# A three-layer feature-crossing kernel: the first layer's fifth chunk as two fp32r passes, one split chunk instead of two in the second layer's mixed group

## The chip, the cores and the metric

The kernel runs on the 8 cores of one Trainium2 chip. Each core takes 64 of the 512 samples and runs the same program. The metric is the device time of the slowest core in microseconds (us).

## What is computed

Three layers of a feature-crossing network. Every layer multiplies each row of its input `h` with each row of `x0` (32 rows), mixes the products with a weight, adds a bias and applies a ReLU; half of the output rows go on, the other half are summed over the last axis.

```
def _cin(x0, Ws, bs):                       # x0: (batch, 32, 64)
    h = x0
    for i in range(3):
        Wk = Ws[i].reshape(128, H, 32)      # H = 32, 64, 64
        xk = relu(einsum('bhd,bmd,ohm->bod', h, x0, Wk) + bs[i][None, :, None])
        if i != 2:
            outs.append(xk[:, :64]); h = xk[:, 64:]
        else:
            outs.append(xk)
    return concatenate([o.sum(axis=-1) for o in outs], axis=1)
```

In the first layer `h` is `x0` itself, so the product of rows h and m is that of m and h.

## The kernel before

A core's 64 samples of 64 columns are cut into 8 tiles of 512 columns. A group `(t, layer, q)` is tile t, layer index 0, 1 or 2, and a quarter q of the products. A chunk is 128 products of rows (partitions) by 512 columns; a group has four. Layer index 0 has one group of four chunks and a fifth chunk by itself (the "narrow" one, L711 to L713 on TensorE, L373 to L388 on VectorE); layer indices 1 and 2 have four groups each. The fifth chunk holds the pairs of rows that lie 4, 12, 20 and 28 apart (mod 32), so each pair twice.

The steps of a group: ScalarE copies an operand into a bank of `HP` (PSUM, two banks, L524). VectorE multiplies it with rows of the table `X` (L371 into a slot of `ZS`, L355 into `ZP`). For a split group ScalarE then converts the product to fp32r (`high`, L538, into `ZH`), GpSimd or VectorE forms the residual (`low`, L494 and L397, into `ZL`), and TensorE runs three fp32r passes per chunk: high part by high weights (L696), high part by low weights (L700), residual by high weights (L707). A plain chunk is one fp32 matmul, which shows as two matmul instructions (L686, and L713 for the fifth chunk). A group of kind "mixed" (q = 2 of layer indices 1 and 2, from tile 1 on) has plain chunks first and then `PARTS[layer]` split ones: two in layer index 1, one in layer index 2.

The order is written out by hand on each engine. `GROUPS` gives TensorE's order, which in the main loop over i = 1 to 6 is the four groups of (i,1), then (i+1,0,0), then the four groups of (i-1,2). VectorE (L415 to L457), ScalarE (L609 to L661) and SyncE (loads, L263 to L302) have their own lists; GpSimd takes the residuals of `POOL_NO` in the order of `GROUPS`. Engines work in order, so an instruction that waits holds all behind it. The waits that matter here:

- `split_low` on TensorE waits for the residual (`wait_low`); after a first-layer group ScalarE's `relu(i+1,0)` waits for it, and the copies for (i+1,1) wait for that ReLU.
- `copy_operand` waits until the use of the same `HP` bank two uses earlier is over; for a first-layer use that is `narrow_ready` (L503).
- `relu3(i-2)` on ScalarE, ahead of `high(i,1,3)`, waits for the last group of (i-2,2).
- Residuals have 3 slots, high parts and products 4 each.

At the start TensorE makes the products' operands for tiles 0 and 1 by matmuls with a 0/1 matrix `CH` (`choose`, L665, 32 rows each), VectorE adds `W1T` to the weights of chunks 1 to 3 (`sum_w1`, L306), and tile 0 runs with plain chunks throughout. In the last tile the groups of layer indices 1 and 2 go in the order q = 0, 1, 3, 2.

Of the kernel before, what the change touches and what calls it, by code (L numbers as in the profile page):

```python
# [19 lines left out]
BATCH, M, D = 512, 32, 64  # L20
B = BATCH // CORES
HID, OUT = 64, 128
T = 512
# [6 lines left out]
Q = 4  # L30
ROWS = 128 + XC
MIXED = 2
PARTS = {1: 2, 2: 1}
WARM, WARM_COLUMNS = (6, 2, 1), 128
# [8 lines left out]
def x_rows():  # L43

    n = np.arange(ROWS)
    return (n % BLK + XC * (n // BLK)) % M


def row_choice():

    return (np.arange(128)[:, None] % M == x_rows()[None, :]).astype(np.float32)


def shift_rows():

    p = np.arange(128)[:, None]
    return p % BLK, x_rows()[p + np.arange(XC)[None, :]]

# [94 lines left out]
def cin_kernel(nc, xrows, xdup, choice, w1, w1t, w2, w3, bias, out):  # L153
# [4 lines left out]
    with ctx:  # L158
# [10 lines left out]
        bias_sb = sb("bias_sb", [128, 3])  # L169
        CH = sb("CH", [128, ROWS])  # L170
        S12 = sb("S12", [128, B + BT])
        S3 = sb("S3", [128, B])
        sb("unused", [128, 200])
        ZS = sb("ZS", [128, PSLOTS, G, T])
# [7 lines left out]
        R12 = sb("R12", [128, T])  # L182
        W1, W1T = sb("W1", [128, G + 1, OUT]), sb("W1T", [128, G - 1, OUT])
        W1H, W1L = sb("W1H", [128, G, OUT], f32r), sb("W1L", [128, G, OUT], f32r)
        WF = {n: sb(f"WF{n}", [128, G * Q - NP[n], OUT]) for n in (1, 2)}
# [24 lines left out]
        operand_copied = sem("operand_copied")  # L210
        narrow_ready, narrow_used = sem("narrow_ready"), sem("narrow_used")
        product_ready, vector_ready = sem("product_ready"), sem("vector_ready")
        plain_used = sem("plain_used")
# [25 lines left out]
        def _(sp):  # L239
            def load_x(t):  # L240
                src = bass.AP(xrows.tensor, t * ROWS * T, [[T, 128], [1, XC * T]])
                to = X[:, t % XSLOTS, :, :].rearrange("p j t -> p (j t)")
                sp.dma_start(to, src).then_inc(x_loaded[t % XSLOTS], 16)

            def load_x_part(t, first, end, landed):
                src = bass.AP(xrows.tensor, (t * ROWS + first) * T, [[T, 128], [1, (end - first) * T]])
                to = X[:, t, first:end, :].rearrange("p j t -> p (j t)")
                sp.dma_start(to, src).then_inc(landed, 16)
# [56 lines left out]
        def _(dve):  # L305
            def sum_w1():  # L306

                dve.wait_ge(w1_loaded, 16)
                dve.wait_ge(w1t_loaded, 16)
                w = W1[:, 1:G, :]  # L310
                nc.vector.tensor_tensor(w, w, W1T[:, :, :], ALU.add).then_inc(w1_summed, 1)
# [61 lines left out]
            def narrow(t):  # L373

                u = USE_NO[t, 0, 0]
                if t:
                    dve.wait_ge(narrow_used, t)
                if t == HEADS - 1:
                    dve.wait_ge(x_loaded[t], 16)
                if t == HEADS - 1:  # L380
                    dve.wait_ge(x_loaded[t], 16)
                if t < PICKED:
                    dve.wait_ge(chosen, (G + 1) * (t + 1))
                    nc.vector.tensor_tensor(ZN[:, :], XD1 if t else XD[:, :], HP[t][:, :],
                                            ALU.mult).then_inc(narrow_ready, 1)
                    return
                nc.vector.tensor_tensor(ZN[:, :], HP[u % BANKS][:, :], X[:, t % XSLOTS, G, :],
                                        ALU.mult).then_inc(narrow_ready, 1)  # L388

            def low(t, layer, q):  # L390
# [27 lines left out]
            product(0, 1, 0)  # L418
            product(0, 1, 1)
            sum12(0)  # L420
            product(0, 1, 2)
# [17 lines left out]
            product(t, 1, 1)  # L439
            low(t, 1, 0)  # L440
            product(t, 1, 3)
            product(t, 1, 2)
            product(t - 1, 2, 0)
            product(t - 1, 2, 1)
            product(t - 1, 2, 2)
            low(t - 1, 2, 0)
            product(t - 1, 2, 3)
            product(t, 2, 0)
            sum12(t)
            product(t, 2, 1)  # L450
            low(t, 2, 0)
            product(t, 2, 3)
            low(t, 2, 3)
            product(t, 2, 2)
            low(t, 2, 2)
            sum12(t + 1)
            sum3(t)  # L457

        @block.gpsimd
        def _(pool):  # L460
# [17 lines left out]
            pool.wait_ge(w1_high, 1)  # L478
            nc.gpsimd.tensor_tensor(W1L[:, :, :], W1[:, 0:G, :], W1H[:, :, :], ALU.subtract).then_inc(w1_low, 1)
            pool.wait_ge(w1_low, 1)  # L480
# [17 lines left out]
        def _(act):  # L498
            def wait_use(u):

                t, layer, lay = USES[u]
                if layer == 0:
                    act.wait_ge(narrow_ready, t + 1)  # L503
                elif LAST_OF[USES[u]] in VECTOR_NO:
                    act.wait_ge(vector_ready, VECTOR_NO[LAST_OF[USES[u]]] + 1)
                else:
                    act.wait_ge(product_ready, SLOT_NO[LAST_OF[USES[u]]] + 1)
# [18 lines left out]
            def high(t, layer, q):  # L526
                g = t, layer, q
                n, c = SPLIT_NO[g], slice(split_chunks(*g).start, G)
                if n >= HSLOTS:
                    act.wait_ge(high_used, n - HSLOTS + 1)  # L530
                    wait_low(act, SPLITS[n - HSLOTS])
                if kind(*g) == "vector":
                    act.wait_ge(vector_ready, VECTOR_NO[g] + 1)
                    src = ZP[:, c, :]
                else:
                    act.wait_ge(product_ready, SLOT_NO[g] + 1)
                    src = ZS[:, SLOT_NO[g] % PSLOTS, c, :]
# [63 lines left out]
            def high_w1():  # L601
                act.wait_ge(w1_summed, 1)
                nc.scalar.activation(W1H[:, :, :], W1[:, 0:G, :], ACT.Copy).then_inc(w1_high, 1)

# [11 lines left out]
            for i in range(1, TILES - 1):  # L616
                copy_operand(i, 1, 1)
                high(i, 1, 0)
                high(i, 1, 1)
                copy_operand(i + 1, 0, 0)  # L620
                high(i, 1, 2)
                if i == 1:
# [7 lines left out]
                if i == 1:  # L630
                    high_weights(2)
                high(i - 1, 2, 0)
# [9 lines left out]
            high(t, 1, 0)  # L642
            high(t, 1, 1)
            copy_operand(t - 1, 2, 0)
            high(t, 1, 3)
            copy_operand(t - 1, 2, 1)
            high(t, 1, 2)
            high(t - 1, 2, 0)
            relu3(t - 2)
            high(t - 1, 2, 1)  # L650
            hidden_rows(t, 1)
            high(t - 1, 2, 2)
            high(t - 1, 2, 3)
            high(t, 2, 0)
            copy_operand(t, 2, 1)
            output_rows(t, 1)
            high(t, 2, 1)
            high(t, 2, 3)
            high(t, 2, 2)
            relu3(t - 1)  # L660
            relu3(t)  # L661

        @block.tensor
        def _(pe):
            def choose(x, t, chunks=range(HEAD)):  # L665

                for c in chunks:
                    rows, to = slice(BLK * (c % NB), BLK * (c % NB) + BLK), ZP[:, c, :] if c < G else HP[t][:, :]
                    nc.tensor.matmul(to, CH[rows, c:c + 128], x[rows, :], start=True, stop=True).then_inc(chosen, 1)  # L669

            def plain(g, acc, w, chunks, first, end=False):
# [3 lines left out]
                for n, c in enumerate(chunks):  # L675
# [3 lines left out]
                    if g == (0, 0, 0) and c == 1:  # L679
                        keep_warm(WARM[2])  # L680
                        narrow(0, acc, False)
                        pe.wait_ge(w1_summed, 1)
                        pe.wait_ge(xd1_loaded, 16)
# [129 lines left out]
```

## Time and profile before

| | us |
|---|---|
| median of the runs before | 239.79 |
| lowest of the runs before | 238.00 |
| profiled execution, device time | 238.31 |
| profiled execution, span of its slowest core (first to last instruction) | 236.5 |
| spans of the 8 cores | 235.3 to 236.5 |

The profile is that of one execution, on the slowest core. Its times count from the first instruction of the span; 1.81 us of the device time lie outside it. A row of a timeline gives the start, the duration from the first to the last of the merged instructions, the engine, the line of the kernel, the operation and what it writes and reads; in brackets stands the idle time of the engine just before it and who ended that. Matmuls overlap: a row's duration is longer than the distance to the next start, and it is the distance that adds up.

### The profile page before, as it was taken

What the parts mean: (1) busy time and instruction counts of PE and PEld (TensorE: products, weight loads), DVE (VectorE), ACT (ScalarE), POOL (GpSimd) and SP (SyncE); (2) the same over time, 40 slices, a digit from 0 to 9 for tenths busy, and PEclk for the clock granted to TensorE, in tenths of its full rate; (3) what the DMA queues carried; (4) which work ended last, traced back from release to release, by engine and by line L of the source; (5) the groups of instructions that cost most, each with busy time, mean ns of one, the idle gap of its engine ahead of it and who ended that gap; (6) DMA issues with size and microseconds to landing.
All of it is one profiled execution on the core that took longest, in us unless ns stands there. A gap on an engine that the chain in (4) does not pass through costs nothing.

```text
span 236.5 us, 2540 instructions; the slowest of 8 cores (235.3 to 236.5 us)
## 1 busy us (share of the span) xinstructions
PE 229.0 (97%) x852; PEld 158.1 (67%) x852; DVE 207.7 (88%) x113; ACT 178.8 (76%) x268; POOL 196.1 (83%) x64
## 2 busy tenths in 40 slices
PE   7999999999999999999999899999999999999994
PEld 5434447656877768767777668768677668776871
DVE  0659999999999799997999799997999889999681
ACT  0336397699889898789888798789897895889432
POOL 1115929998999999998999999999999999979900
PEclk9999999999999999999999999999999999999999
DMA  6899997216850393025900387012000210001000
GB/s 118 259 268 347 341 291 242 54 47 158 269 197 0 89 252 147 0 46 139 305 2 0 80 186 224 0 26 65 0 0 0 55 35 4 0 0 44 0 3 13
DMA packets 6814, 25.48 MB, mean 108 GB/s; under 512 B 1552, under 2 KB 2064, under 8 KB 5392
## 3 DMA queue, kind: packets, MB, share of 16 engines
q1 hardware_dynamic: 6800, 25.31, 37.3%
q8 instruction: 7, 0.11, 0.2%
q14 instruction: 7, 0.06, 0.1%
HBM read 21.57 MB, written 0.07 MB: 91 GB/s over the span
## 4 chain that ended last, share of the span: by engine, by line
POOL 41%; PE 25%; issue 21%; ACT 12%; DVE 0%; ACTq 0%; POOLq 0%
POOL ZL L494 37%; PE ACC L707 7%; ACT ZH L538 7%; PE ACC L686 6%; PE ACC L696 3%; PE ACC L700 3%; POOL H L469 2%; PE ACC L760 2%; POOL WL L474 2%; ACT HP L524 2%; ACT H L572 1%; PE ZP L669 1%; PE ACC L713 1%; PE HP L669 1%; ACT WH L607 1%
## 5 line engine op out<-in xcount | busy, mean ns | idle before, releaser
L494 POOL TENSOR_TENSOR ZL<-ZS,ZH 128x2048 fp32r<-128x2048 f32 (+2 forms) x48 | 181.5, 3813 | 9.9 <-ACT ZH L538 9.0
L371 DVE TENSOR_TENSOR ZS<-HP,X 128x2048 f32<-128x2048 f32 x53 | 119.2, 2281 | 2.5 <-ACT HP L524 2.1
L538 ACT ACTIVATE ZH<-ZS 128x2048 fp32r<-128x2048 f32 (+2 forms) x49 | 76.8, 1582 | 10.2 <-DVE ZS L371 9.8
L696 PE MATMUL ACC<-ZH,WH 128*128 128x512 f32 x202 | 62.5, 423 | 0.0
L707 PE MATMUL ACC<-ZL,WH 128*128 128x512 f32 x202 | 56.0, 391 | 0.5 <-POOL ZL L494 0.5
L700 PE MATMUL ACC<-ZH,WL 128*128 128x512 f32 x202 | 55.6, 390 | 0.0
L696 PEld LDWEIGHTS ACC<-ZH,WH 128*128 128x128 f32 x202 | 37.9, 188 | 13.7 <-issue 4.8
L700 PEld LDWEIGHTS ACC<-ZH,WL 128*128 128x128 f32 x202 | 37.9, 188 | 9.7 <-issue 1.9
L707 PEld LDWEIGHTS ACC<-ZL,WH 128*128 128x128 f32 x202 | 37.7, 188 | 9.4 <-POOL ZL L494 1.5
L355 DVE TENSOR_TENSOR ZP<-HP,X 128x2048 f32<-128x2048 f32 x16 | 36.7, 2292 | 6.8 <-ACT HP L524 6.7
L397 DVE TENSOR_TENSOR ZL<-ZP,ZH 128x2048 fp32r<-128x2048 f32 x16 | 36.5, 2284 | 2.5 <-ACT ZH L538 2.5
L538 ACT ACTIVATE ZH<-ZP 128x2048 fp32r<-128x2048 f32 x16 | 30.0, 1875 | 11.2 <-DVE ZP L355 11.2
L686 PE MATMUL ACC<-ZS,WF 128*128 128x512 f32 x80 | 36.9, 591 | 0.0
L686 PEld LDWEIGHTS ACC<-ZS,WF 128*128 128x128 f32 x80 | 15.1, 189 | 13.2 <-issue 12.0
L524 ACT ACTIVATE HP<-H 128x512 f32<-128x512 f32 x30 | 17.6, 588 | 6.7 <-POOL H L469 6.3
L597 ACT ACTIVATE ACC<-ACC,bias_sb 128x64 f32<-128x64 f32 x56 | 16.3, 299 | 4.4 <-PE ACC L707 4.4
L569 ACT ACTIVATE H<-ACC,bias_sb 64x512 f32<-64x512 f32 x16 | 10.9, 683 | 5.5 <-PE ACC L707 4.8
L686 PE MATMUL ACC<-ZS,X 128*128 128x512 f32 x28 | 12.3, 592 | 0.0
L597 ACT ACTIVATION_READ_ACCUMULATOR ACC<-ACC,bias_sb 128x1 f32 x56 | 12.2, 219 | 0.0
L686 PE MATMUL ACC<-ZS,W 128*128 128x512 f32 x24 | 12.1, 640 | 0.0
L581 ACT ACTIVATE R<-ACC,bias_sb 64x512 f32<-64x512 f32 x16 | 10.9, 684 | 0.4
L469 POOL COPY H<-H 32x512 f32<-32x512 f32 x8 | 4.9, 609 | 6.0 <-ACT H L569 5.6
(46 smaller groups left out, 117.8 us busy)
## 6 DMA issues: line engine op xcount, KB each, us to landing
X<-in_xrows SPq DMA_DIRECT2D x4, 2048.0 KB, 11.3
X<-in_xrows SPq DMA_DIRECT2D x6, 1024.0 KB, 13.2
XD<-in_xdup SPq DMA_DIRECT2D x7, 256.0 KB, 5.2
H<-H SPq DMA_DIRECT2D x14, 128.0 KB, 2.3
H<-H SPq DMA_DIRECT2D x28, 64.0 KB, 2.1
X<-in_xrows SPq DMA_DIRECT2D x1, 1280.0 KB, 20.3
X<-in_w SPq DMA_DIRECT2D x1, 896.0 KB, 13.8
X<-in_w SPq DMA_DIRECT2D x1, 832.0 KB, 23.2
```

Source lines behind the costliest of these rows:

```text
L355: nc.vector.tensor_tensor(ZP[:, :, :], h, x, ALU.mult).then_inc(vector_ready, 1)
L371: nc.vector.tensor_tensor(ZS[:, m % PSLOTS, :, :], h, x, ALU.mult).then_inc(product_ready, 1)
L397: nc.vector.tensor_tensor(ZL[:, n % LSLOTS, c, :], z[:, c, :], ZH[:, n % HSLOTS, c, :], ALU.subtract).then_inc(low_by_dve, 1)
L494: nc.gpsimd.tensor_tensor(ZL[:, n % LSLOTS, c, :], ZS[:, m % PSLOTS, c, :], ZH[:, n % HSLOTS, c, :], ALU.subtract).then_inc(low_by_pool, 1)
L524: nc.scalar.activation(HP[u % BANKS][:, :], src, ACT.Copy).then_inc(operand_copied, 1)
L538: nc.scalar.activation(ZH[:, n % HSLOTS, c, :], src, ACT.Copy).then_inc(high_ready, 1)
L569: nc.scalar.activation(H[layer][hid, 0, :], acc[hid, :], ACT.Relu, bias=b[hid, :]).then_inc(hidden_done[layer], 1)
L597: last = nc.scalar.activation(acc[:, row], acc[:, row], ACT.Relu, bias=b, accum_out=S3[:, BT * t + n:BT * t + n + 1])
L686: last = nc.tensor.matmul(acc, w[n], ZS[:, m % PSLOTS, c, :], start=(first and n == 0), stop=(end and c == G - 1))
L696: nc.tensor.matmul(acc, wh[:, k, :], ZH[:, n % HSLOTS, c, :], start=(first and k == 0), stop=False)
L700: last = nc.tensor.matmul(acc, wl[:, k, :], ZH[:, n % HSLOTS, c, :], start=False, stop=False)
L707: last = nc.tensor.matmul(acc, wh[:, k, :], ZL[:, n % LSLOTS, c, :], start=False, stop=(end and k == len(chunks) - 1))
```

## The change

- The shift table gets a run of 40 rows per block of 32 partitions instead of one run of 136, so that the fifth chunk's partitions 64 to 127 hold the same pairs as partitions 0 to 63, in another order of the factors. The loads of `X` read it with new strides; `CH` grows from 136 to 256 columns.
- The fifth chunk's weights are now summed with their transposed ones like those of chunks 1 to 3 (`W1T` of four chunks, placed in `H[0]`), and split into high and low parts.
- Tiles 2 to 7: VectorE writes the fifth chunk's product back into its `HP` bank; ScalarE converts it to fp32r into `NA` (`high_narrow`); VectorE replaces rows 64 to 127 of `NA` by the residual (`low_narrow`). TensorE runs one pass of 128 rows with the high weights (high part and residual together) and one of 64 rows with the low weights. Tiles 0 and 1 keep an fp32 matmul, of 64 rows.
- The next copy into that `HP` bank waits for `low_narrow` instead of `narrow`.
- `PARTS[1]` goes from 2 to 1: in the mixed groups of layer index 1 three chunks are plain and one is split; the pieces of `w2` move accordingly.
- Order: `sum12` moves behind the first two products of (i-1,2); `high(i,1,2)` moves ahead of `copy_operand(i+1,0,0)`; the last tile's lists are rearranged.

The diff, cut to its core:

```diff
-ROWS = 128 + XC
+RUN = BLK + XC
+ROWS = NB * RUN
+HALF = 128 // 2
-PARTS = {1: 2, 2: 1}
+PARTS = {1: 1, 2: 1}
...
-        CH = sb("CH", [128, ROWS])
+        CH = sb("CH", [128, 256])
...
-        W1, W1T = sb("W1", [128, G + 1, OUT]), sb("W1T", [128, G - 1, OUT])
-        W1H, W1L = sb("W1H", [128, G, OUT], f32r), sb("W1L", [128, G, OUT], f32r)
+        W1 = sb("W1", [128, G + 1, OUT])
+        W1T = H[0][:, 1, :].rearrange("p (c o) -> p c o", o=OUT)
+        W1H, W1L = sb("W1H", [128, G + 1, OUT], f32r), sb("W1L", [128, G + 1, OUT], f32r)
+        NA = sb("NA", [128, T], f32r)
...
-                src = bass.AP(xrows.tensor, t * ROWS * T, [[T, 128], [1, XC * T]])
+                src = bass.AP(xrows.tensor, t * ROWS * T, [[RUN * T, NB], [T, BLK], [1, XC * T]])
...
             def narrow(t):
 
                 u = USE_NO[t, 0, 0]
-                if t:
+                if t == 1:
                     dve.wait_ge(narrow_used, t)
...
-                nc.vector.tensor_tensor(ZN[:, :], HP[u % BANKS][:, :], X[:, t % XSLOTS, G, :],
+                dve.wait_ge(product_ready, SLOT_NO[t, 0, 0] + 1)
+                nc.vector.tensor_tensor(HP[u % BANKS][:, :], HP[u % BANKS][:, :], X[:, t % XSLOTS, G, :],
                                         ALU.mult).then_inc(narrow_ready, 1)
+
+            def low_narrow(t):
+
+                dve.wait_ge(narrow_high, t - PICKED + 1)
+                rows, bank = slice(HALF, 128), HP[USE_NO[t, 0, 0] % BANKS]
+                nc.vector.tensor_tensor(NA[rows, :], bank[rows, :], NA[rows, :], ALU.subtract).then_inc(narrow_low, 1)
...
                 product(i + 1, 0, 0)
                 narrow(i + 1)
-                sum12(i)
                 product(i - 1, 2, 0)
                 product(i - 1, 2, 1)
+                low_narrow(i + 1)
+                sum12(i)
                 low(i - 1, 2, 0)
...
                 if layer == 0:
-                    act.wait_ge(narrow_ready, t + 1)
+                    if t < PICKED:
+                        act.wait_ge(narrow_ready, t + 1)
+                    else:
+                        act.wait_ge(narrow_low, t - PICKED + 1)
...
+            def high_narrow(t):
+
+                act.wait_ge(narrow_ready, t + 1)
+                act.wait_ge(narrow_used, t)
+                nc.scalar.activation(NA[:, :], HP[USE_NO[t, 0, 0] % BANKS][:, :], ACT.Copy).then_inc(narrow_high, 1)
...
                 high(i, 1, 1)
+                high(i, 1, 2)
                 copy_operand(i + 1, 0, 0)
-                high(i, 1, 2)
...
                 copy_operand(i - 1, 2, 0)
+                if i == 1:
+                    high_weights(2)
+                high_narrow(i + 1)
                 if i > 1:
                     high(i + 1, 0, 0)
...
             def narrow(t, acc, end):
-                pe.wait_ge(narrow_ready, t + 1)
-                nc.tensor.matmul(acc, W1[:, G, :], ZN[:, :], start=False, stop=end).then_inc(narrow_used, 1)
+                if t < PICKED:
+                    pe.wait_ge(narrow_ready, t + 1)
+                    nc.tensor.matmul(acc, W1[0:HALF, G, :], ZN[0:HALF, :], start=False, stop=end).then_inc(narrow_used, 1)
+                    return
+                pe.wait_ge(narrow_low, t - PICKED + 1)
+                nc.tensor.matmul(acc, W1H[:, G, :], NA[:, :], start=False, stop=False)
+                nc.tensor.matmul(acc, W1L[0:HALF, G, :], NA[0:HALF, :], start=False, stop=end).then_inc(narrow_used, 1)
```

## Rows read from the trace of the kernel before

**Rows 1.** The page: busy time of each engine; GB/s in 40 slices.
```profile
PE 229.0 (97%) x852; PEld 158.1 (67%) x852; DVE 207.7 (88%) x113; ACT 178.8 (76%) x268; POOL 196.1 (83%) x64
...
GB/s 118 259 268 347 341 291 242 54 47 158 269 197 0 89 252 147 0 46 139 305 2 0 80 186 224 0 26 65 0 0 0 55 35 4 0 0 44 0 3 13
```

**Rows 2.** The chain that ended last: start, duration, what (whole span).
```profile
18.07 0.61 POOL H L469
18.74 0.62 POOL H L469
...
77.15 1.21 PE ACC L707 x4
...
185.84 1.21 PE ACC L707 x4
```

**Rows 3.** Timeline of TensorE around two round starts: start, duration, what [idle before].
```profile
75.84 1.02 PE L713 MATMUL ACC<-ZN,W 128*128 128x512 f32 x2
...
102.73 1.02 PE L713 MATMUL ACC<-ZN,W 128*128 128x512 f32 x2
104.25 1.19 PE L707 MATMUL ACC<-ZL,W1H 128*128 128x512 f32 x4 [0.50 <-POOL ZL L494]
105.28 1.08 PE L696 MATMUL ACC<-ZH,WH 128*128 128x512 f32 x4
...
108.03 1.07 PE L696 MATMUL ACC<-ZH,WH 128*128 128x512 f32 x4
```

**Rows 4.** Timeline of TensorE, tile 2's first-layer group with plain chunks.
```profile
45.76 1.19 PE L707 MATMUL ACC<-ZL,WH 128*128 128x512 f32 x4 [0.21 <-POOL ZL L494]
46.79 3.60 PE L686 MATMUL ACC<-ZS,W 128*128 128x512 f32 x8
50.23 1.02 PE L713 MATMUL ACC<-ZN,W 128*128 128x512 f32 x2
51.17 1.20 PE L696 MATMUL ACC<-ZH,WH 128*128 128x512 f32 x4
```

**Rows 5.** Groups by form: line, engine, operation, shapes, count | busy us, mean ns.
```profile
L494 POOL TENSOR_TENSOR ZL<-ZS,ZH 128x2048 fp32r<-128x2048 f32 x34 | 156.2, 4619 | 9.2 <-ACT ZH L538 8.4 <-PE ACC L707 0.8
L494 POOL TENSOR_TENSOR ZL<-ZS,ZH 128x1024 fp32r<-128x1024 f32 x7 | 16.9, 2413 | 0.0
L494 POOL TENSOR_TENSOR ZL<-ZS,ZH 128x512 fp32r<-128x512 f32 x7 | 9.1, 1303 | 0.6 <-ACT ZH L538 0.6
...
L407 DVE TENSOR_REDUCE S<-R 64x8 f32<-64x512 f32 x2 | 1.4, 676 | 0.0
...
L538 ACT ACTIVATE ZH<-ZS 128x1024 fp32r<-128x1024 f32 x7 | 7.3, 1045 | 0.0
L538 ACT ACTIVATE ZH<-ZS 128x512 fp32r<-128x512 f32 x8 | 5.0, 623 | 4.7 <-DVE ZS L371 4.7
```

**Rows 6.** Timeline of VectorE in one round.
```profile
108.10 2.30 DVE L355 TENSOR_TENSOR ZP<-HP,X 128x2048 f32<-128x2048 f32 x1 [1.19 <-ACT HP L524]
...
121.30 0.68 DVE L387 TENSOR_TENSOR ZN<-HP,X 128x512 f32<-128x512 f32 x1
...
129.52 4.49 DVE L371 TENSOR_TENSOR ZS<-HP,X 128x2048 f32<-128x2048 f32 x2 [0.35 <-ACT HP L524]
135.51 2.30 DVE L355 TENSOR_TENSOR ZP<-HP,X 128x2048 f32<-128x2048 f32 x1 [1.50 <-ACT HP L524]
```

**Rows 7.** Timeline of ScalarE in that round: the conversion of (i,1,3).
```profile
119.30 1.93 ACT L538 ACTIVATE ZH<-ZS 128x2048 fp32r<-128x2048 f32 x1
```

**Rows 8.** Timeline of TensorE at the start: 32-row matmuls between 128-row ones.
```profile
15.80 1.12 PE L669 MATMUL HP<-H,CH 32*128 32x512 f32 x2
16.85 3.70 PE L686 MATMUL ACC<-ZS,W 128*128 128x512 f32 x8
```

**Rows 9.** Timeline of VectorE at the start.
```profile
20.36 2.29 DVE L371 TENSOR_TENSOR ZS<-HP,X 128x2048 f32<-128x2048 f32 x1 [0.38 <-DMA X<-in_xrows]
```

**Rows 10.** Timeline of TensorE in the last tile.
```profile
206.00 1.20 PE L707 MATMUL ACC<-ZL,WH 128*128 128x512 f32 x4 [0.26 <-POOL ZL L494]
```

More of the change, by code:

```diff
@@ L45, in x_rows @@
     n = np.arange(ROWS)
-    return (n % BLK + XC * (n // BLK)) % M
+    return (n % RUN + XC * (n // RUN)) % M
 def row_choice():
-    return (np.arange(128)[:, None] % M == x_rows()[None, :]).astype(np.float32)
+    p, x = np.arange(128)[:, None], shift_rows()[1].T
+    return (p % M == np.concatenate([x[p[:, 0] // BLK], x[[G] * 128]], axis=1)).astype(np.float32)
 def shift_rows():
     p = np.arange(128)[:, None]
-    return p % BLK, x_rows()[p + np.arange(XC)[None, :]]
+    return p % BLK, x_rows()[RUN * (p // BLK) + p % BLK + np.arange(XC)[None, :]]
 def in_order():
@@ L169, in cin_kernel @@
         bias_sb = sb("bias_sb", [128, 3])
-        CH = sb("CH", [128, ROWS])
+        CH = sb("CH", [128, 256])
         S12 = sb("S12", [128, B + BT])
         S3 = sb("S3", [128, B])
-        sb("unused", [128, 200])
+        sb("unused", [128, 80])
         ZS = sb("ZS", [128, PSLOTS, G, T])
@@ L211, in cin_kernel @@
         narrow_ready, narrow_used = sem("narrow_ready"), sem("narrow_used")
+        narrow_high, narrow_low = sem("narrow_high"), sem("narrow_low")
         product_ready, vector_ready = sem("product_ready"), sem("vector_ready")
@@ L245, in load_x_part @@
             def load_x_part(t, first, end, landed):
-                src = bass.AP(xrows.tensor, (t * ROWS + first) * T, [[T, 128], [1, (end - first) * T]])
+                src = bass.AP(xrows.tensor, (t * ROWS + first) * T, [[RUN * T, NB], [T, BLK], [1, (end - first) * T]])
                 to = X[:, t, first:end, :].rearrange("p j t -> p (j t)")
@@ L309, in sum_w1 @@
                 dve.wait_ge(w1t_loaded, 16)
-                w = W1[:, 1:G, :]
+                w = W1[:, 1:G + 1, :]
                 nc.vector.tensor_tensor(w, w, W1T[:, :, :], ALU.add).then_inc(w1_summed, 1)
@@ L375, in narrow @@
                 u = USE_NO[t, 0, 0]
-                if t:
+                if t == 1:
                     dve.wait_ge(narrow_used, t)
-                if t == HEADS - 1:
-                    dve.wait_ge(x_loaded[t], 16)
                 if t == HEADS - 1:
@@ L419, in _ @@
             product(0, 1, 1)
+            product(0, 1, 2)
             sum12(0)
-            product(0, 1, 2)
             product(0, 1, 3)
@@ L439, in _ @@
             product(t, 1, 1)
+            product(t, 1, 3)
             low(t, 1, 0)
-            product(t, 1, 3)
             product(t, 1, 2)
@@ L445, in _ @@
             product(t - 1, 2, 2)
+            product(t - 1, 2, 3)
             low(t - 1, 2, 0)
-            product(t - 1, 2, 3)
+            sum12(t)
             product(t, 2, 0)
-            sum12(t)
             product(t, 2, 1)
@@ L452, in _ @@
             product(t, 2, 3)
+            product(t, 2, 2)
             low(t, 2, 3)
-            product(t, 2, 2)
+            sum12(t + 1)
             low(t, 2, 2)
-            sum12(t + 1)
             sum3(t)
@@ L478, in _ @@
             pool.wait_ge(w1_high, 1)
-            nc.gpsimd.tensor_tensor(W1L[:, :, :], W1[:, 0:G, :], W1H[:, :, :], ALU.subtract).then_inc(w1_low, 1)
+            nc.gpsimd.tensor_tensor(W1L[:, :, :], W1[:, :, :], W1H[:, :, :], ALU.subtract).then_inc(w1_low, 1)
             pool.wait_ge(w1_low, 1)
@@ L602, in high_w1 @@
                 act.wait_ge(w1_summed, 1)
-                nc.scalar.activation(W1H[:, :, :], W1[:, 0:G, :], ACT.Copy).then_inc(w1_high, 1)
+                nc.scalar.activation(W1H[:, :, :], W1[:, :, :], ACT.Copy).then_inc(w1_high, 1)
             def high_weights(layer):
@@ L627, in _ @@
                 copy_operand(i - 1, 2, 0)
+                if i == 1:
+                    high_weights(2)
+                high_narrow(i + 1)
                 if i > 1:
                     high(i + 1, 0, 0)
-                if i == 1:
-                    high_weights(2)
                 high(i - 1, 2, 0)
@@ L643, in _ @@
             high(t, 1, 1)
+            high(t, 1, 3)
             copy_operand(t - 1, 2, 0)
-            high(t, 1, 3)
+            relu3(t - 2)
+            high(t, 1, 2)
             copy_operand(t - 1, 2, 1)
-            high(t, 1, 2)
             high(t - 1, 2, 0)
-            relu3(t - 2)
             high(t - 1, 2, 1)
+            high(t - 1, 2, 2)
             hidden_rows(t, 1)
-            high(t - 1, 2, 2)
+            output_rows(t, 1)
             high(t - 1, 2, 3)
@@ L655, in _ @@
             copy_operand(t, 2, 1)
-            output_rows(t, 1)
             high(t, 2, 1)
             high(t, 2, 3)
+            relu3(t - 1)
             high(t, 2, 2)
-            relu3(t - 1)
             relu3(t)
@@ L667, in choose @@
                 for c in chunks:
+                    n = 128 * (c // NB)
                     rows, to = slice(BLK * (c % NB), BLK * (c % NB) + BLK), ZP[:, c, :] if c < G else HP[t][:, :]
-                    nc.tensor.matmul(to, CH[rows, c:c + 128], x[rows, :], start=True, stop=True).then_inc(chosen, 1)
+                    nc.tensor.matmul(to, CH[rows, n:n + 128], x[rows, :], start=True, stop=True).then_inc(chosen, 1)
             def plain(g, acc, w, chunks, first, end=False):
@@ L680, in plain @@
                         keep_warm(WARM[2])
+                        pe.wait_ge(w1_summed, 1)
                         narrow(0, acc, False)
-                        pe.wait_ge(w1_summed, 1)
                         pe.wait_ge(xd1_loaded, 16)
@@ L784 @@
     w1 = w[:, hrow, xrow[:, :G + 1]].transpose(1, 2, 0)
-    w1t = w[:, xrow[:, 1:G], hrow].transpose(1, 2, 0)
+    w1t = w[:, xrow[:, 1:G + 1], hrow].transpose(1, 2, 0)
     upper_first = np.r_[HID:OUT, 0:HID]
```

## Prediction

> **What bounds the kernel now.** I read four views. First the busy times: TensorE 97%, VectorE 88%, GpSimd 83%, ScalarE 76% [rows 1]. The share of TensorE is inflated, since a matmul's row is longer than the distance to the next one; nothing is decided by it. Then the chain that ended last: it repeats. I call "round" the stretch between two starts of `split_low` of a first-layer group (t,0,0), where TensorE takes up the residual that GpSimd has just written. The first start is 77.15, the second 104.25, the fifth 185.84: four rounds in 108.69, 27.17 each [rows 2, 3]. Third, TensorE's own timeline: before each start it stands still. The fifth chunk (L713) needs 0.86; it starts at 75.84 and 102.73, so TensorE is free at 76.70 and 103.59 and goes on only at 77.15 and 104.25, released by GpSimd [rows 2, 3]. So its own work is 103.59 - 77.15 = 26.44 per round, and some 0.7 of 27.17 is a wait for GpSimd. Last, VectorE's timeline: it goes from 108.10 to 135.51 with only two waits, 0.35 and 1.50, both for an operand copied by ScalarE [rows 6]. Each wait also breaks an overlap of 0.08, so its own work is 27.41 - 0.43 - 1.58 = 25.4. Three engines thus lie within 2 us of the round, and removing one bound meets the next soon.
>
> **TensorE.** Twelve fp32r passes take 105.28 to 108.03, so 0.23 each [rows 3]; eight fp32 instructions take 46.79 to 50.23, so a plain chunk (two of them) costs 0.86 [rows 4].
> - Mixed group of layer index 1: one chunk goes from three fp32r passes (0.69) to one plain chunk (0.86): +0.17, for tiles 1 to 7.
> - Fifth chunk of tiles 2 to 7: one plain chunk (0.86) becomes two fp32r passes (0.46): -0.40. But the second pass uses 64 rows only. No row shows that; the nearest is the 32-row pick of `HP`, whose two instructions start at 15.80 and give way at 16.85: 1.05 where two 128-row instructions take 0.86, so 0.19 for going to the other row size and back [rows 8]. Bounds: 0 (the new pass is one short one, perhaps covered) and 0.38 (twice the row). I take 0.19, the nearest row. The fifth chunk then saves 0.21, and with the mixed group a round of TensorE changes by -0.04 (bounds -0.23 and +0.15).
>
> The Trainium skill (TensorEngine Tiling (Array Packing), Key Properties) says that changing the tiling mode, not just the tile, drains TensorE; the 1.05 against 0.86 agrees [rows 8]. It speaks against the second pass, and with it the round stays near 26.4, without it 26.2.
>
> - Tiles 0 and 1 keep fp32 but with 64 rows: three switches more, 3 x 0.09 = +0.27 before layer index 1.
>
> **GpSimd.** The mixed residual shrinks from 1024 to 512 columns: 2.41 to 1.30, -1.11 per round [rows 5]. That is more than TensorE's wait, so GpSimd stops being what ends the round: what remains is when ScalarE hands it (i,1,3). That conversion starts at 119.30, 15.05 after the round start, and takes 1.93 [rows 7]; it follows VectorE's product and `relu3`, neither of which moves within the round. With two residuals of 4.6 behind it [rows 5] and about 0.1 of handover the next round starts 26.3 after this one.
>
> **VectorE.** Added per round: `low_narrow`, 64x512. Half the partitions buy nothing (a 64-partition sum of 512 columns takes 0.68 [rows 5], the 128-partition product of the fifth chunk 0.68, of which 0.60 to the next start, by the same overlap of 0.08 [rows 6]), so +0.60, bounds 0.60 and 0.69. `narrow` now waits for the product just before it on the same engine. No VectorE row has that; GpSimd's copies that wait for each other leave 0.06 between them [rows 2], where VectorE overlaps by 0.08, so +0.14; upper bound a wait for another engine, 0.35 + 0.08 = 0.43 [rows 6]. It also writes PSUM in place of SBUF, which costs nothing for a product (2.30 into `ZP`, 4.49 for two into `ZS` [rows 6]). Behind it are queued the products of layer index 2, and ScalarE's conversions of them. Sum 25.4 + 0.74 = 26.1. The 0.35 wait should vanish: `sum12` and `low_narrow` now stand ahead of the product that waited for ScalarE's copy. At 26.1 VectorE stays under the round, by 0.3 only.
>
> **ScalarE.** Added: `high_narrow`, 128x512, 0.62 by the nearest row; removed: half of a 1024-column conversion, 1.05 - 0.62 = 0.42 [rows 5]. The sum is small, the place is not: it stands ahead of the conversion of (i+1,0,0) and waits for `narrow`, which in the round from 104.25 starts at 121.30, now 0.14 later [rows 6], and ends at 122.1. `high_narrow` then ends at 122.7 and the conversion, 1.9 long as in [rows 7], at 124.6. GpSimd will want it one residual after taking (i,1,3), at 121.3 + 4.6 = 125.9: 1.3 of cover. Without it each us late would lengthen each round by one. `low_narrow` follows `narrow` and two products of 2.2 and ends near 127.1. TensorE comes to the fifth chunk near 130.0 (104.25 + 26.44 - 0.86 + 0.17), and ScalarE wants the `HP` bank for the copy that released VectorE at 129.52 [rows 6], so after 128: both are covered.
>
> **Loads.** The choice matrix grows by 60 KB, `w1t` by 64 KB, the first piece of `w2` shrinks by 64 KB; the table's strides change, not the bytes per partition. VectorE's product at 20.36 waited 0.38 for the table [rows 9]; 60 KB ahead of it take 0.22 at the 268 GB/s that the page shows in its third slice [rows 1]: +0.2 for VectorE. TensorE is busy with plain chunks of tile 0 meanwhile and does not feel it.
>
> **The sum.**
> 1. Up to the round start at 77.15. TensorE is through the fifth chunk of tile 2 at 50.23 + 0.86 = 51.09 [rows 4]. New: +0.27, +0.17, -0.21, and its stand before 45.76, for GpSimd, goes (0.21 shown, 0.38 with the overlap of 0.16 that full flow has); so 50.95. The next group (0,2,0) also waits for ScalarE's output rows of tile 1, which come 0.2 earlier (two products no longer behind `sum12`, 0.6, less 0.14 and 0.2), so it starts at 50.95 instead of 51.17. From there to 76.70 it worked 25.53; now 25.5, which gives 76.45 for 77.15: -0.7.
> 2. Four rounds: 26.4 each (TensorE 26.4, handover to GpSimd 26.3, VectorE 26.1) against 27.17: -3.1.
> 3. From 185.84 on there is no first-layer work: +0.17 for the last mixed group. The wait at 206.00 (0.26 shown, 0.42 with the overlap) [rows 10] stays, as the residual that ends it comes before the mixed one.
>
> Together -3.6. The profiled execution took 238.31 (span 236.5 plus 1.81 around it): 234.7. The median shown, 239.79, is 0.6% above the profiled execution; runs like the median would end near 236.2, which the range holds.
>
> **Rivals.**
> - A, the forecast: TensorE becomes gapless within the rounds, 234.7; with the switch between 0.1 and 0.38, 233.9 to 236. For it: the waits to be won are some 0.7 a round, and GpSimd gains 1.11. Chance 0.63.
> - B, the switch costs nothing and the handover waits vanish too. All TensorE waits named here, about 0.7 at each of five round starts, 0.38 and 0.42 [rows 3, 4, 10], and -1.2 of its work (6 x -0.40 + 7 x 0.17) make -5.5: 232.8 is the floor. Over 2% is below 233.5, so it needs almost all of that. Against it: the 26.3 of the handover. 232.8 to 233.9, chance 0.13.
> - C, the relief of GpSimd is hidden: VectorE takes over. With 0.43 for the self-wait, 0.69 for `low_narrow` and the 0.43 for the copy still there, it needs 25.4 + 1.55 = 26.95: the four rounds give 0.9 and the start perhaps 0.5, so about 237; if the change does nothing at all in the rounds, 238.3 + 0.2. For it: only 0.3 of margin. Against: what it waits for in ScalarE comes earlier. 236 to 238.5, chance 0.18.
> - D, slower: ScalarE, which works in order, stands for `narrow` ahead of the conversion of (i+1,0,0). It decides once that conversion ends more than 1.3 late, and past 2.1 late (1.3 plus the 0.8 that a round gains) a round is longer than before. Over 2% (4.8 us in some five rounds) needs 3 us late. Against it: `narrow` runs at 121.30 already [rows 6], so ScalarE stands well under 1, not 3. 239 to 244, chance 0.06.
>
> About 2% is what a measurement of this kernel can tell from no change. Faster by more: most of B, 0.12. Slower by more: most of D, 0.05. The rest, 0.83, is within 2%. The range takes A, the lower half of C and nearly all of B: 233.3 to 237.6. A's own range is 233.9 to 236.
>
> **What would show it.** Round starts 26.4 apart, with no wait for GpSimd before them (A); the second L713-like pass and the one after it at 0.3 rather than 0.23 (the switch); GpSimd idle near 1 us per round, in front of (i,1,3), released by ScalarE (handover); VectorE without its 0.35 wait (against C); ScalarE's stand before `high_narrow` well under 1 (against D). It is wrong if a round starts more than 26.8 after the last one, or if the wait reappears at another group's residual or at the fifth chunk.

## The result, and the profile after

The forecast was 234.7 us. The changed kernel takes 316.28 us (median; 315.83 to 316.97) against 239.72 for the kernel before: ratio 1.322 (95% interval 1.317 to 1.327). Times and ratios from here on leave out the slow runs, which lie over 1.5% above the fastest of their kernel or have one die at a lower granted clock (one of 272.16 stands in the median of 239.79 given above), except on the first chip of the experiments, where nearly all are slow. The profiled execution took 316.72, its slowest core spans 314.9, the others 302.7 to 312.6. The change is slower by a third, and no range or rival came near it.

The page after: busy times, DMA share in tenths, GB/s in 40 slices.

```profile
PE 244.1 (78%) x845; PEld 163.7 (52%) x845; DVE 213.6 (68%) x119; ACT 179.0 (57%) x274; POOL 188.2 (60%) x64
...
DMA  6522345224213322422323332422333002000100
GB/s 175 153 100 100 127 146 145 106 106 147 107 47 94 100 69 60 112 73 78 107 100 118 80 81 66 96 68 73 98 110 93 1 0 50 19 2 0 33 4 6
```

The same DMA line of the page before:

```profile
DMA  6899997216850393025900387012000210001000
```

The engines have about the work that was forecast: GpSimd 188.2 (196.1 in [rows 1]), VectorE 213.6 (207.7), ScalarE 179.0 (178.8). They stand still for the rest. Against the 242 to 347 GB/s of slices 3 to 7 in [rows 1], these slices now move 100 to 146; the 16 DMA engines are busy for 2 to 5 tenths where they were busy for 7 to 9. The transfers trickle on, slice after slice, to the 31st of 40. Two stretches with X loads under way, after (columns: stretch; us and busy of TensorE, its weight loads, VectorE, ScalarE, GpSimd; granted clock; DMA share; GB/s):

```profile
12.00:22.00 10.00, 10.00 (x22) 3.69 (x18) 3.04 (x3) 3.23 (x5) 3.05 (x5) 0.84 0.25 94
130.00:149.00 19.00, 8.14 (x31) 5.40 (x29) 4.22 (x2) 1.86 (x1) 5.43 (x2) 0.80 0.25 75
```

and two such stretches of the kernel before:

```profile
12.00:22.00 10.00, 10.00 (x29) 4.00 (x29) 6.94 (x6) 3.94 (x6) 2.93 (x5) 1.00 1.01 324
82.00:91.00 9.00, 9.00 (x36) 6.41 (x36) 9.00 (x5) 8.17 (x15) 8.50 (x3) 1.00 0.84 251
```

A share of 0.25, in both stretches, is what four of the sixteen DMA engines show when they are always busy and twelve are idle. The trace also lists each DMA packet with its start and duration: four are under way at once for 93% and 95% of the two stretches after, sixteen or more for 91% of the first one before. A packet itself is not slower: one of 8 KB takes a mean of 0.36 us in the first stretch after and 0.35 before. The chain that ended last (start, duration, what), after:

```profile
3.53 19.59 DMA X<-in_xrows
...
25.58 7.54 SPq L261
33.16 29.47 DMA X<-in_xrows
64.40 6.32 SPq L266
71.43 21.09 DMA H<-H
97.72 18.83 DMA X<-in_xrows
...
128.14 22.28 DMA H<-H
```

Where [rows 2] repeated GpSimd and TensorE, there are now loads of `X`, copies of `H` into their places, and SyncE's issues. The waits of that core (engine, line, waited for: us in total, times, longest) say who is late:

```profile
POOL ZL L506 <- ACT ZH L553: 84.7, 14, 28.3
ACT HP L539 <- DMA H<-H: 47.0, 4, 18.6
DVE ZS L377 <- ACT HP L539: 41.1, 4, 16.9
DVE ZS L377 <- DMA X<-in_xrows: 20.0, 2, 10.9
```

ScalarE waits 47.0 for copies of `H`, so VectorE waits 41.1 for ScalarE's operand, and GpSimd 84.7 for conversions that wait for both: mostly one cause, told three times (read from the order of the waits, not tried by itself). Only four copies of `H` are that late; those of 128 KB land in a median of 2.5 us, 2.3 before. SyncE's timeline at the start (start, duration of the issue):

```profile
8.74 15.37 SPq L254 DMA_DIRECT2D X<-in_xrows  x2
24.16 8.96 SPq L261 DMA_DIRECT2D XD<-in_xdup  x1
...
34.84 9.96 SPq L283 DMA_DIRECT2D X<-in_w  x1
```

and the last two of these issues before:

```profile
10.97 0.33 SPq L255 DMA_DIRECT2D XD<-in_xdup  x1
...
11.87 0.65 SPq L277 DMA_DIRECT2D X<-in_w  x1
```

Issues that took 0.33 and 0.65 at the same places of the list now take 9 to 10 us (15.4 for the two of `X`, 1.77 before), so the loads behind them are not even handed over. And the small transfers suffer, though they read what they read before; DMA issues (count, size, median us to landing), after:

```profile
XD<-in_xdup SPq DMA_DIRECT2D x7, 256.0 KB, 23.5
```

and before:

```profile
XD<-in_xdup SPq DMA_DIRECT2D x7, 256.0 KB, 5.2
```

What differs for DMA is the source of the `X` load: `[[T, 128], [1, XC * T]]` became `[[RUN * T, NB], [T, BLK], [1, XC * T]]`, with four blocks (`NB`) outermost instead of 128 rows. Theory: the outermost dimension decides over how many engines a load is spread, four here. The rival: the order of the addresses (32 rows, then a jump) makes the reads slow, or the arithmetic part has lengthened the kernel.

### The profile page after: what moved, and what is told of

The parts are those of the page before. It is cut to its first block, busy times and chain, and to the rows that moved or that the text cites. A ratio compares the mean times of both kernels' runs of the same rounds, so it can differ in the third digit from the quotient of the medians.

```text
span 314.9 us, 2545 instructions; the slowest of 8 cores (302.7 to 314.9 us)
## 1 busy us (share of the span) xinstructions
PE 244.1 (78%) x845; PEld 163.7 (52%) x845; DVE 213.6 (68%) x119; ACT 179.0 (57%) x274; POOL 188.2 (60%) x64
## 4 chain that ended last, share of the span: by engine, by line
DMA 42%; PE 18%; POOL 11%; issue 11%; ACT 7%; SPq 7%; DVE 2%; ACTq 0%; POOLq 0%; DVEq 0%
DMA X<-in_xrows 22%; DMA H<-H 21%; POOL ZL L506 11%; PE ACC L730 6%; ACT ZH L553 4%; PE ACC L719 4%; PE ACC L723 4%; PE ACC L709 4%; SPq L266 4%; SPq L261 3%; ACT H L590 1%; DVE ZS L377 1%; ACT HP L539 1%; ACT H L593 0%; DVE ZS L366 0%
## 5 line engine op out<-in xcount | busy, mean ns | idle before, releaser
L506 POOL TENSOR_TENSOR ZL<-ZS,ZH 128x2048 fp32r<-128x2048 f32 (+1 forms) x48 | 173.6, 3641 | 88.8 <-ACT ZH L553 84.7
L377 DVE TENSOR_TENSOR ZS<-HP,X 128x2048 f32<-128x2048 f32 x53 | 119.4, 2282 | 65.4 <-ACT HP L539 41.1
L719 PE MATMUL ACC<-ZH,WH 128*128 128x512 f32 x195 | 64.6, 446 | 38.5 <-ACT ZH L553 23.6
L553 ACT ACTIVATE ZH<-ZS 128x2048 fp32r<-128x2048 f32 (+1 forms) x49 | 73.8, 1522 | 16.8 <-DVE ZS L377 13.6
L730 PE MATMUL ACC<-ZL,WH 128*128 128x512 f32 x195 | 57.2, 407 | 13.7 <-DVE ZL L408 12.3
L723 PE MATMUL ACC<-ZH,WL 128*128 128x512 f32 x195 | 56.8, 406 | 0.0
L709 PE MATMUL ACC<-ZS,WF 128*128 128x512 f32 x96 | 43.8, 592 | 0.0
L709 PEld LDWEIGHTS ACC<-ZS,WF 128*128 128x128 f32 x96 | 18.1, 189 | 17.0 <-issue 15.8
L709 PE MATMUL ACC<-ZS,X 128*128 128x512 f32 x26 | 16.7, 803 | 9.8 <-DVE ZS L377 5.9
L709 PEld LDWEIGHTS ACC<-ZS,X 128*128 128x128 f32 x26 | 6.6, 262 | 19.7 <-issue 12.7
L486 POOL TENSOR_TENSOR WL<-X,WH 128x1664 fp32r<-128x1664 f32 x2 | 7.5, 3726 | 8.7 <-ACT WH L628 8.7
## 6 DMA issues: line engine op xcount, KB each, us to landing
XD<-in_xdup SPq DMA_DIRECT2D x7, 256.0 KB, 23.5
```

The costliest lines, as they stand in the source:

```text
L377: nc.vector.tensor_tensor(ZS[:, m % PSLOTS, :, :], h, x, ALU.mult).then_inc(product_ready, 1)
L506: nc.gpsimd.tensor_tensor(ZL[:, n % LSLOTS, c, :], ZS[:, m % PSLOTS, c, :], ZH[:, n % HSLOTS, c, :], ALU.subtract).then_inc(low_by_pool, 1)
L709: last = nc.tensor.matmul(acc, w[n], ZS[:, m % PSLOTS, c, :], start=(first and n == 0), stop=(end and c == G - 1))
L719: nc.tensor.matmul(acc, wh[:, k, :], ZH[:, n % HSLOTS, c, :], start=(first and k == 0), stop=False)
L723: last = nc.tensor.matmul(acc, wl[:, k, :], ZH[:, n % HSLOTS, c, :], start=False, stop=False)
L730: last = nc.tensor.matmul(acc, wh[:, k, :], ZL[:, n % LSLOTS, c, :], start=False, stop=(end and k == len(chunks) - 1))
```

## Experiments: is it the four blocks?

The first four kernels ran on a chip that granted TensorE a mean clock of 0.80 to 0.93 on every core in every kernel, the one before too (0.84 to 0.91, 265.45 us), so their times are compared with each other alone. The expectations below are for a chip that is not held down.

**A run per 8 partitions, and per 16.** The whole change stays; the table gets 16, or 8, blocks.

```
+PER = 8          (runs16: 16)
-RUN = BLK + XC
-ROWS = NB * RUN
+RUN = PER + XC
+ROWS = 128 // PER * RUN
...
-  [[RUN * T, NB], [T, BLK], [1, XC * T]]
+  [[RUN * T, 128 // PER], [T, PER], [1, XC * T]]
```

> The changed kernel with one edit: the shift table has a run per 8 partitions, so the source of an X load has 16 blocks outermost instead of 4; same bytes, same 128 pieces. Theory L (the load's outermost dimension of 4 confines it to 4 of the 16 DMA engines; share 0.25 where only an X load runs): a load of 2048 KB lands in about 11 us again, DMA share 0.8 or more while it runs, and the kernel takes what the prediction worked out for the arithmetic, 233 to 237. Rival F (the fifth chunk's new chain over ScalarE and VectorE, or the new orders, hold the kernel): still 310 to 320, with the share at about 0.8. Rival T (the table's new layout itself, read over more rows): 300 or more, as this table is larger still (256 rows against 160).

> The same with a run per 16 partitions: 8 blocks outermost. Theory L: 8 engines, share about 0.5 under an X load, about 140 GB/s, 2048 KB in some 15 us; loads of a round (27 us) are then hidden again, but the start, where some 7 MB must land, is later by 10 to 20 us: 245 to 260. Rivals F and T: no different from the changed kernel, 310 to 320.

Measured: 270.08 with 16 blocks, 292.22 with 8. The latter is 1.10 times the kernel before there, somewhat more than theory L's 245 to 260 would make. Eight blocks, core 0, two stretches with X loads:

```profile
13.00:23.00 10.00, 10.00 (x25) 3.76 (x22) 5.40 (x5) 4.66 (x6) 2.83 (x5) 1.00 0.54 183
82.00:91.00 9.00, 9.00 (x33) 6.28 (x32) 8.91 (x6) 6.08 (x6) 9.00 (x3) 0.91 0.57 129
```

The share is half, with 4 blocks a quarter; with 16 blocks the page shows 9 tenths in its best slices. The packet lists of the slowest cores agree: from 13 to 23 us, eight packets are under way at once for most of the time with 8 blocks, sixteen or more all the time with 16. So from 4 to 16, the count of outermost blocks is the count of engines that work. That a jump in the addresses is slow would have made 16 blocks, which jump more often, the worst. It has a part all the same: with 8 and with 16 blocks a packet of 8 KB takes 0.6 us in that stretch, in `flat`, next, 0.37.

**One row list per partition (`flat`).** The table is written out for each partition, so the load has 128 outermost and no overlap.

```
-  src = bass.AP(xrows.tensor, t * ROWS * T, [[RUN * T, NB], [T, BLK], [1, XC * T]])
+  src = bass.AP(xrows.tensor, t * 128 * XC * T, [[XC * T, 128], [1, XC * T]])
...
```

> The changed kernel with a table that holds each partition's 8 rows one after the other (1024 rows a tile), so that an X load has 128 partitions outermost, as before the change. Theory L: 233 to 237, within 1 of the kernel with runs of 8 partitions. Rival T: slower than that one, as nothing of the table is shared between partitions. Rival F: 310 to 320.

Measured: 269.32, and the profiled execution of 262.22 with slices of 295 to 345 GB/s. The fault is gone. What the arithmetic gains could not be read at that clock: this kernel and the one with 16 blocks lie 1 to 2% above the kernel before there.

**The kernel before with the new table, the wider `CH` and the new loads alone.**

```
-  src = bass.AP(xrows.tensor, t * ROWS * T, [[T, 128], [1, XC * T]])
+  src = bass.AP(xrows.tensor, t * ROWS * T, [[RUN * T, NB], [T, BLK], [1, XC * T]])
...
```

> The kernel before with the new table, the wider choice matrix and the new load form alone; fifth chunk, mixed group and orders as before. Theory L: as slow as the changed kernel, 310 to 325, share 0.25 under X loads. Rival F: 238 to 242.

> The kernel before with the new table, choice matrix and load form alone, on a chip whose TensorE clock is not held down. Theory L: 310 to 325, as the changed kernel or a few us more. Rival F (the fifth chunk's chain or the new orders): 238 to 242.

Measured: 326.73 on the first chip, and 322.1 on another: ratio 1.343 (1.333 to 1.353). No pass, no conversion and no order of work is changed here, and the loss is all there. Two stretches of it on the second chip, columns as above:

```profile
13.00:23.00 10.00, 7.05 (x16) 2.49 (x14) 1.83 (x3) 3.28 (x5) 2.42 (x4) 1.00 0.24 77
82.00:91.00 9.00, 0.59 (x2) 0.00 (x0) 0.15 (x1) 0.00 (x0) 4.49 (x1) 0.67 0.25 105
```

**The same table, each load cut in four** (`split4`): four loads of 32 partitions, with 32 outermost.

```
+  for k in range(NB):
+      src = bass.AP(xrows.tensor, (t * ROWS + RUN * k) * T, [[T, BLK], [1, XC * T]])
+      to = X[BLK * k:BLK * k + BLK, t % XSLOTS, :, :].rearrange("p j t -> p (j t)")
...
```

> The changed kernel with its own table of 4 runs, but each X load cut into four loads of 32 partitions (32 outermost), so no load has 4 outermost. Theory L: 16 engines again, share above 0.8; four times the issues on SyncE at the start cost some us of landing there: 235 to 243. Rival T: still 300 or more, as table, rows and bytes are those of the changed kernel.

Measured: 246.41, ratio 1.027 (1.022 to 1.031), above the 235 to 243 of theory L. The same bytes from the same addresses of the same table, and 1.322 has become 1.027. So nearly all of the loss is the form of the access, not the table. It doesn't reach `flat`: its chain holds an X load of 25.03 and a copy of `H` of 14.93, at the start. From 13 to 23 us its DMA share is 1.02, so all engines work, but they move 210 GB/s where `flat_again`, below, moves 344 at a share of 1.00; a packet of 8 KB takes 0.66 us there for 0.37.

**16 blocks again,** on the second chip.

> The changed kernel with a run per 8 partitions (16 blocks outermost in an X load), on a chip whose TensorE clock is not held down. Theory L (the outermost dimension of 4 confines an X load to 4 of 16 DMA engines): as the kernel with the table laid out partition by partition, 235 to 238, rounds of 26.45, DMA share above 0.8 while an X load runs alone. Rival T (the table's layout with jumps): above 250.

Measured: 241.23 and 243.30, ratio 1.010 (0.991 to 1.029): the times lie above theory L's 235 to 238, and the interval does not tell the kernel from the one before. Its chain on the slowest core still has a copy of `H` that waits 13.08 us at the start, at 41.66. On core 0 a whole-tile load lands in a median of 13.8 us after its issue, in `flat_again` in 9.5 (before, on the profiled core: 11.3). All engines work (share 1.03 from 13 to 23 us on the slowest core), but a packet of 8 KB takes 0.61 us. Whether that is the blocks or the overlap of their rows stays open, as the kernel before has overlapping rows too and its packets take 0.38 in that stretch.

**X loads of tiles 4 to 7 from ScalarE.** Are the small copies late because they stand behind X in SyncE's queue?

```
+  def load_x(t):                       (in ScalarE's list)
+      act.wait_ge(product_ready, SLOT_NO[ENDS[t - XSLOTS, 2]] + 1)
...
+      act.dma_start(to, src).then_inc(x_loaded[t % XSLOTS], 16)
```

> The changed kernel with its own 4-block loads, but the four whole-tile loads (tiles 4 to 7) issued by ScalarE instead of SyncE, so that the copies H<-H and XD stand in another ring than these loads. The loads of the start stay as they are. If the loss in the rounds is the small copies standing behind an X load in the ring of the same four engines: the waits for H<-H (47 us) shrink to a third or less, later rounds fall to 27 to 30, 275 to 295 in all. If it is the lateness of X itself: no change, 310 to 320.

Measured: 339.07, ratio 1.414 (1.390 to 1.437). Waits of its slowest core:

```profile
ACT HP L531 <- DMA H<-H: 52.0, 4, 15.0
...
DVE HP L384 <- DMA X<-in_xrows: 21.0, 1, 21.0
```

Neither forecast of the time came. The copies wait as before (52.0 against 47.0), three of the four late ones behind loads that ScalarE issued, so the first theory fell: which queue issues X does not matter to them. That both use the same busy engines fits it; no run took the copies to other engines. What is new is a wait of 21.0 for the rest of tile 3: its load, issued by SyncE at 97.12, lands 34.37 later (18.83 in the changed kernel, chain above), with that of tile 4 issued by ScalarE at 98.55. That the two now share the few engines, where tile 4's stood behind tile 3's in one queue, is the likely reason, not tried by itself.

## Experiments: what is the arithmetic worth?

These four ran beside the kernel before on a third chip (239.77 there). None of them differs from it by as much as 2%; where the interval of the ratio leaves out 1, the sign is clear.

> The changed kernel with the table laid out partition by partition (128 partitions outermost in an X load), on another chip if one is given. By the recorded working: rounds of 26.4 against 27.17, no TensorE wait for GpSimd ahead of a round start, 3.6 less than the kernel before (ratio 0.985). If VectorE or ScalarE holds the rounds (rival C): 26.9, ratio 0.995. If the fifth chunk's chain hurts (rival D): a ratio above 1.

**`flat` again:** 238.18 (235.16 to 238.67), ratio 0.989 (0.982 to 0.995). The spans are 231.9 to 234.4, but for core 4 with 236.4; the median is 232.9. Core 4 loses some 3.6 at the start: its two tile-0 matmuls at 8.90 take 1.91, on core 0 1.02, both at a granted clock of 1.00; the cause stays open. TensorE of core 3 around two round starts, whose first-layer rows answer to [rows 3]:

```profile
102.39 0.39 PE L740 MATMUL ACC<-NA,W1H 128*128 128x512 f32 x1
102.71 0.50 PE L741 MATMUL ACC<-NA,W1L 64*128 64x512 f32 x1
103.13 1.18 PE L730 MATMUL ACC<-ZL,W1H 128*128 128x512 f32 x4
...
129.16 0.50 PE L741 MATMUL ACC<-NA,W1L 64*128 64x512 f32 x1
129.59 1.18 PE L730 MATMUL ACC<-ZL,W1H 128*128 128x512 f32 x4
```

129.59 - 103.13 = 26.46, and no wait for GpSimd stands before a start, where [rows 3] had 0.50. VectorE of the same core in that round, to be held against [rows 6]:

```profile
102.60 4.48 DVE L377 TENSOR_TENSOR ZS<-HP,X 128x2048 f32<-128x2048 f32 x2
...
115.79 4.48 DVE L377 TENSOR_TENSOR ZS<-HP,X 128x2048 f32<-128x2048 f32 x2
120.30 0.70 DVE L392 TENSOR_TENSOR HP<-HP,X 128x512 f32<-128x512 f32 x1
...
123.11 2.28 DVE L377 TENSOR_TENSOR ZS<-HP,X 128x2048 f32<-128x2048 f32 x1
125.42 0.70 DVE L399 TENSOR_TENSOR NA<-HP,NA 64x512 fp32r<-64x512 f32 x1
126.15 0.69 DVE L418 TENSOR_REDUCE S<-R 128x8 f32<-128x512 f32 x1
126.87 2.29 DVE L408 TENSOR_TENSOR ZL<-ZP,ZH 128x2048 fp32r<-128x2048 f32 x1
129.07 4.48 DVE L377 TENSOR_TENSOR ZS<-HP,X 128x2048 f32<-128x2048 f32 x2
```

It has no idle bracket left: 26.47 of work in a round of 26.46. VectorE is full. So is TensorE: its timeline shows no wait anywhere in this round, and the chain of core 3 stays on TensorE through all four rounds.

**The kernel before with `PARTS` alone** (`parts_only`).

```
-PARTS = {1: 2, 2: 1}
+PARTS = {1: 1, 2: 1}
```

> The kernel before with PARTS of layer index 1 at 1 instead of 2, nothing else. If GpSimd ends the round: 1.11 less for GpSimd, 0.17 more for TensorE, so rounds of 26.6 and TensorE gapless, 2 to 3 less in all (ratio 0.99). If the relief of GpSimd is hidden: ratio 1.00 to 1.005, as only the 0.17 per tile is left.

Measured: 236.58, ratio 0.986 (0.982 to 0.989). Its chain has the first and the fifth round start at

```profile
76.52 0.92 PE ACC L707 x4
...
182.70 0.93 PE ACC L707 x4
```

so 26.55 per round, by TensorE, which has no wait at a round start; VectorE keeps gaps (0.35, 0.60, 0.34). One constant, and no new table, is worth as much as the whole change with mended loads, as far as these intervals tell.

**`flat` with the old `PARTS`** (`narrow_only`): the new fifth chunk alone.

> The changed kernel with the table laid out partition by partition and PARTS of layer index 1 back at 2: the fifth chunk's two passes and the orders alone. If GpSimd ends the round: rounds stay at 27.1 to 27.2, ratio 1.00 (0.997 to 1.003), with TensorE's wait ahead of a round start longer by about 0.2. If the fifth chunk's chain over ScalarE and VectorE costs something, it shows here first: above 27.2.

Measured: 239.38, ratio 1.002 (0.997 to 1.008). TensorE saves, and waits:

```profile
102.83 0.39 PE L740 MATMUL ACC<-NA,W1H 128*128 128x512 f32 x1
103.15 0.50 PE L741 MATMUL ACC<-NA,W1L 64*128 64x512 f32 x1
104.35 1.21 PE L730 MATMUL ACC<-ZL,W1H 128*128 128x512 f32 x4 [0.70 <-POOL ZL L506]
```

The round stays at 27.20 (first and fifth start at 77.25 and 186.04), ended by GpSimd as in [rows 3]; the wait has grown from 0.50 to 0.70 here and to 0.90 at the next start.

**`flat` with a second pass of 128 rows** (`full_pass`; it adds the product of two low parts): no change of row size.

```
-  nc.tensor.matmul(acc, W1L[0:HALF, G, :], NA[0:HALF, :], ...
+  nc.tensor.matmul(acc, W1L[:, G, :], NA[:, :], ...
```

> The changed kernel with the table laid out partition by partition, and the second pass of the fifth chunk over 128 rows instead of 64 (it also adds the product of two low parts). If going to 64 rows and back costs TensorE 0.19: the two passes take 0.46 instead of 0.65, and the kernel gains up to 0.2 per round on the one with 64 rows, 0.5 to 1 in all. If it costs nothing: no difference.

Measured: 235.83 and 237.89, ratio 0.988 (0.982 to 0.994), rounds of 26.49 (core 0, 75.57 to 181.52 for four): no gain over `flat`. TensorE of core 0:

```profile
101.31 0.39 PE L740 MATMUL ACC<-NA,W1H 128*128 128x512 f32 x1
101.53 0.39 PE L741 MATMUL ACC<-NA,W1L 128*128 128x512 f32 x1
102.12 1.19 PE L730 MATMUL ACC<-ZL,W1H 128*128 128x512 f32 x4 [0.20 <-POOL ZL L506]
```

The second pass follows after 0.22 instead of 0.32, but the next start waits 0.20 for the residual. TensorE isn't what ends this round. The chain of the slowest core, core 6, over one round:

```profile
79.31 1.20 PE ACC L730 x4
...
94.53 1.93 ACT ZH L553
...
101.13 4.65 POOL ZL L506
105.83 1.20 PE ACC L730 x4
```

This is the path that the prediction put at 26.3: the conversion of (i,1,3) on ScalarE, two residuals on GpSimd, the next start. It takes 26.52 here, as the conversion starts 15.22 after the round start instead of 15.05, and the residuals and handovers behind it take the rest.

## Why the prediction was wrong

**Loads: the step that failed.** It said "the table's strides change, not the bytes per partition", and put nothing for it: its 0.2 us for VectorE is the price of 60 KB more choice matrix. The bytes are indeed the same. The list of strides also got another outermost count, 4 for 128, and with that the loads went from a share of 0.84 to 1.01 to one of 0.25. With the new table and `CH` but without the rest of the change it costs a ratio of 1.343, some 82 us. The Trainium skill (DMA: Bandwidth & Descriptors, Why a DMA increments its semaphore by 16 and not by 1) says that the number of DMA engines is the largest one up to 16 that divides the slowest dimension larger than 1 of both access patterns; its Rules for kernel authors say that an outermost size below 16 confines the whole transfer. The traces agree: 0.25 with 4 blocks, 0.54 to 0.57 with 8. With that, an estimate could have been made ahead of the run from the trace before: it shows 251 GB/s in a stretch of steady rounds, at which 2048 KB take 8.4 us, so 33 at a quarter of it, and a round has 27.2. No rival held a slower load, so the range had no place for the result.

What that set off was told above: late tiles, blocked issues of SyncE, late copies of `H`, and engines waiting behind. How the 77 us divide between these was not measured. TensorE's granted clock is 0.886 to 0.900 over the cores' spans; its busy time is 244.1 for 229.0 [rows 1].

The other steps can be judged where the loads are mended, in `flat_again`:

- **The sum.** Round start forecast at 76.45, seen at 76.68 on core 3 (75.24 to 79.73 on the eight); rounds 26.4 forecast, 26.45 seen; span 232.9 forecast, 232.9 the median of the cores; 234.7 is 0.985 of the profiled time before, measured 0.989 (0.982 to 0.995). The parts of the sum agree less well than the sum, which in part is luck: errors below have opposite signs.
- **GpSimd.** The mixed residual is 1.30 as forecast (the form's row in `flat_again`, below), and `parts_only` (0.986) with `narrow_only` (1.002) shows that the whole gain hangs on this edit. The handover, put at 26.3, takes 26.5 in `full_pass`.
- **TensorE.** +0.17 for the mixed group: `parts_only` has 26.55 where 26.44 + 0.17 = 26.61 was to be. The fifth chunk takes 0.32 + 0.42 = 0.74 to the next start instead of 0.65. The way to 64 rows costs 0.32 - 0.23 = 0.09; with the way back, at most 0.42 - 0.23 = 0.19, that is up to 0.28 for the 0.19 taken. For the way back there is only this bound: `full_pass` shows that the residual would hardly have been there earlier.
- **VectorE.** Forecast 25.4 + 0.74 = 26.1; it is 26.47. The terms: 0.11 for the wait on its own product (4.51 instead of 4.40 for two, forecast 0.14); 0.73 for `low_narrow` (0.60); 0.11 more for the product ahead of it (2.31 for 2.20); 0.12 more for `sum12` (0.72, in `parts_only` 0.60). Together 1.07, and 25.4 + 1.07 = 26.47. So an overlap of about 0.1 that the forecast counted on is lost four times, not once. Rival C's mechanism is partly true: VectorE has become as long as the round, but at 26.45, not 26.95. That it ends the round is not shown: the chain of `flat_again` stays on TensorE there, that of `full_pass` goes over the handover in the rounds read above. Three paths lie within 0.1 of each other, TensorE, VectorE and the handover.
- **ScalarE.** It stands 0.44 before `high_narrow`, "well under 1" (its timeline, below), and rival D did not come about.

Of `flat_again`, core 3, the group of GpSimd's mixed residuals by form, which answers to [rows 5]:

```profile
L506 POOL TENSOR_TENSOR ZL<-ZS,ZH 128x512 fp32r<-128x512 f32 x14 | 18.3, 1304 | 1.6 <-ACT ZH L553 1.3
```

and ScalarE's timeline where it waits for `narrow`:

```profile
121.03 0.60 ACT L559 ACTIVATE NA<-HP 128x512 fp32r<-128x512 f32 x1 [0.44 <-DVE HP L392]
```

So the fp32r fifth chunk saves 26.55 - 26.45 = 0.10 per round over `PARTS` alone, too little to be measured here, and it is for its sake that the table and the loads were changed. Of all kernels run `parts_only` has the lowest ratio to the kernel before; `flat_again` and `full_pass` lie within each other's intervals and its own.

## What to carry to other kernels

When an access pattern changes, compare the outermost count of source and destination before the bytes; 4 and 8 cost engines here, and the DMA share of a stretch with only that load under way tells how many work. When several engines lie within 1 us of the same bound, try each part of a change by itself: one constant gave all of the measurable gain here, and relieving TensorE alone, in `narrow_only`, only turned its time into a wait. A transfer that is hidden today has a margin, and that margin belongs in the forecast as a price with a rival of its own.

## What was not expected of the hardware

- A load on four engines delays others that are not so confined: a 256 KB load lands in a median of 23.5 us for 5.2, and the copies of `H` keep their waits (52.0, 47.0) when X is issued from another engine.
- An issue itself can stand: 9 to 10 us on SyncE, for 0.33 and 0.65 at the same places before.
- 16 blocks of 8 partitions with overlapping rows use all engines and still land later than 128 separate rows (13.8 against 9.5 us median for 2048 KB on core 0). Each packet takes longer: 0.61 us for 8 KB against 0.37, while with four engines at work it took 0.36.
